# TensorE's order in the experts' layers: one unit at a time, or two by two

### Which function is being tuned?

```python
topk_vals, topk_idx = jax.lax.top_k(x @ gate_w + gate_b, 2)
topk_w = jax.nn.softmax(topk_vals, axis=-1)
h = relu(einsum('bsh,ehf->bsef', x, w1) + b1)            # up
expert_out = einsum('bsef,efh->bseh', h, w2) + b2        # down
sel = take_along_axis(expert_out, topk_idx[..., None], axis=2)
y = x + sum(topk_w[..., None] * sel, axis=2)
```

### What was edited?

The loop over the units steps by two. It issues two downs, then the first spread that they allow, then two ups, then the second spread if there is one. In L0, L1 and L3 every unit has a spread; in L2 an expert has two units, so a pair has one spread or none. What is computed is the same.

```diff
-                    for u in range(len(units)):
-                        c, e, n = units[u]
+                    for u in range(0, len(units), 2):
                         if u % NB == shared:
-                            add_biases(c)
+                            add_biases(units[u][0])
                         down(u)
-                        if e is not None and turn[u] % per == per - 1 and turn[u] // per + 2 < len(WIDE) * E:
-                            spread(turn[u] // per + 2)
-                        if u + ring + 1 < len(units):
-                            up(u + ring + 1)
+                        down(u + 1)
+                        spreads = [turn[k] // per + 2 for k in (u, u + 1) if k in turn and turn[k] % per == per - 1
+                                   and turn[k] // per + 2 < len(WIDE) * E]
+                        for s in spreads[0:1]:
+                            spread(s)
+                        for k in (u + ring + 1, u + ring + 2):
+                            if k < len(units):
+                                up(k)
+                        for s in spreads[1:2]:
+                            spread(s)
```

### What does the profiler show before the change?

One profiled execution on the slowest core, in us unless ns is written; L12 is line 12 of the kernel. 1 busy time (PEld: TensorE's weight loads), 2 busy tenths in 40 slices (PEclk: granted clock), 3 DMA queues, 4 the chain that ended last, 5 costly groups with the idle time before them and its releaser, 6 DMA issues. The chain is left out here.

```text
span 2831.5 us, 37161 instructions
## 1 busy us (share of the span) xinstructions
PE 2410.7 (85%) x12115; PEld 849.0 (30%) x12115; DVE 2368.6 (84%) x2441; ACT 1500.2 (53%) x2800; POOL 1942.2 (69%) x1479
## 2 busy tenths in 40 slices
PE   6888888888888888888888888977889897899898
PEld 2222222222222222222222222311563534532522
DVE  6999999999999999999999999999445556722556
ACT  4445454444454444555555456644565565655565
POOL 5999999999999999999999999999110002100000
PEclk8999999999999999999999999999999999999999
DMA  4222222232322222223222222331100005400000
GB/s 154 80 88 78 86 80 89 76 89 77 87 85 80 85 80 85 77 82 115 83 90 82 81 65 77 86 90 50 74 1 1 1 1 140 117 1 1 1 1 12
DMA packets 100170, 192.75 MB, mean 68 GB/s; under 512 B 16528, under 2 KB 49552, under 8 KB 99344
## 3 DMA queue, kind: packets, MB, share of 16 engines
q1 hardware_dynamic: 99984, 190.46, 22.5%
HBM read 159.13 MB, written 15.14 MB: 62 GB/s over the span
## 5 line engine op out<-in xcount | busy, mean ns | idle before, releaser
L636 POOL TENSOR_TENSOR ssm_weighed<-ssm_state,ssm_c_rep 128x750 f32<-128x750 f32 (+2 forms) x960 | 1358.7, 1433 | 82.3 <-DVE ssm_state L583 79.0
L531 ACT ACTIVATE work<-work,a_neg 128x750 f32<-128x750 f32 (+3 forms) x960 | 784.4, 818 | 685.9 <-PE work L335 679.3
L335 PE MATMUL work<-ssm_stack,ssm_weights 96*128 96x512 bf16 (+3 forms) x2867 | 717.5, 333 | 322.3 <-DVE ssm_state L583 306.1
L583 DVE TENSOR_TENSOR_SCAN ssm_state<-work,ssm_dbx 128x750 f32<-128x750 f32 (+2 forms) x576 | 902.9, 1594 | 11.5 <-ACT work L531 6.0
L385 PE MATMUL ysum<-ssm_weighed,ssm_weights 128*64 128x375 f32 (+1 forms) x3584 | 798.2, 524 | 0.0
L583 DVE TENSOR_TENSOR_SCAN ssm_state<-work,ssm_pool_dbx 128x750 f32<-128x750 f32 (+2 forms) x384 | 615.8, 1604 | 4.9 <-ACT work L533 4.0
L626 POOL TENSOR_TENSOR ssm_pool_dbx<-ssm_rows_in,ssm_b_rep 128x750 f32<-128x750 f32 (+2 forms) x384 | 547.1, 1425 | 28.5 <-DMA ssm_rows_in<-dx_rows 28.3
L566 DVE TENSOR_TENSOR ssm_dbx<-work,ssm_b_rep 128x750 f32<-128x750 f32 (+2 forms) x576 | 496.4, 862 | 18.4 <-PE work L335 18.1
L335 PEld LDWEIGHTS work<-ssm_stack,ssm_weights 96*128 96x128 bf16 x2867 | 182.5, 98 | 1081.5 <-DVE ssm_state L583 688.7
L385 PEld LDWEIGHTS ysum<-ssm_weighed,ssm_weights 128*64 128x64 f32 x3584 | 180.5, 137 | 284.2 <-issue 255.4
L484 ACT ACTIVATE ssm_part<-ysum 128x375 bf16<-128x375 f32 (+1 forms) x136 | 65.6, 483 | 123.0 <-PE ysum L329 123.0
(11 more groups left out here) (476 smaller groups left out, 2506.5 us busy)
## 6 DMA issues: line engine op xcount, KB each, us to landing
ssm_rows_in<-dx_rows SPq DMA_DIRECT2D x614, 187.5 KB, 3.3
ssm_stack<-ssm_part SPq DMA_DIRECT2D x144, 93.8 KB, 3.0
ssm_rows_in<-dx_rows SPq DMA_DIRECT2D x52, 187.0 KB, 3.3
ssm_rows_in<-dx_rows SPq DMA_DIRECT2D x102, 93.5 KB, 2.7
skewL<-atL2pad SPq DMA_DIRECT2D x16, 282.0 KB, 3.0
dx_rows<-ssm_delta_x SPq DMA_DIRECT2D x12, 375.0 KB, 2.5
atL2sh<-skewL SPq DMA_DIRECT2D x16, 280.5 KB, 3.6
skewL<-atL2pad SPq DMA_DIRECT2D x16, 267.3 KB
```

Of the source, the lines that this page charges most:

```text
L335: mm = pe.matmul(work[:, start + a:start + b], selector[:, 128 * (k % 16):128 * (k % 16) + 128], stack[gr.i % 2][k // 16][:, 2 * h + t, a: ...
L531: op = act.activation(later, later, ACT.Exp, scale=a_neg[:, PAIRS * gr.layer + k:PAIRS * gr.layer + k + 1])
L583: dve.tensor_tensor_scan(state[u % RING][:, 0:gr.width], work[:, at:at + gr.width], source[:, 0:gr.width], 0.0, ALU.mult, ALU.add).then_in ...
L636: pool.tensor_tensor(weighed[u % PAST][:, 0:gr.width], state[u % RING][:, 0:gr.width], repeated(c_rep, gr, h), ALU.mult).then_inc(weighed_ ...
```

### What were the times without the change?

| | us |
|---|---|
| time, median of 3 (lowest to highest) | 2836.61 (2836.4 to 2839.18) |
| the profiled execution: its own time, its span | 2833.43, 2831.5 |
| L0: first down to last sum, of this the tail | 2147.01 to 2195.10, tail from 2175.84 |
| L1: first down to last sum, of this the tail | 2279.3 to 2327.40, tail from 2308.13 |
| L2: first down to last matmul of the downs | 2520.86 to 2625.82, tail from 2613.82 |
| L3: first down to last sum, of this the tail | 2716.68 to 2817.47, tail from 2793.13 |
| L3, 2716.7 to 2816.5 (99.80 us): PE, DVE, ACT busy | 98.97, 61.85, 59.32 |

### Faster or slower?

| | before | after |
|---|---|---|
| time, median (lowest to highest), us | 2836.7 (2834.97 to 2839.18, 6 runs) | 2822.56 (2821.4 to 2835.44, 6 runs) |
| profiled execution's span, us | 2831.5 | 2820.1 |
| L0: first down to start of the last sum, us | 2147.0 to 2194.4: 47.4 | 2147.5 to 2194.7: 47.2 |
| L1 | 2279.3 to 2326.7: 47.4 | 2279.8 to 2326.9: 47.1 |
| L2 | 2520.9 to 2627.4: 106.5 | 2520.8 to 2619.9: 99.1 |

What follows compares the result with a forecast made beforehand. The prediction took TensorE to bound the stretch; 17 us saved on switches in 49 pairs less 5 us lost in the tails made 12 us less, 2824.5 us, range 2820 to 2830.

Steps and rivals of the forecast that it cites:

- 0.35 us a pair: Pairs with ups: switches between kinds of matmul fall away, 0.20 + 0.16 us a pair, 17 us over 49 pairs.
- TensorE bounds the stretches with ups: L3's loop: TensorE is busy for 98.97 of 99.80 us at full clock, the two other engines for some 60.
- The two savings: In each pair with ups: second up 0.84 us instead of 1.04, second down 0.83 instead of 0.99.
- The assumption that an up followed by a spread costs the same 1.04 as one followed by a down: In pairs with ups: up to spread was assumed to cost the same 1.04 us as up to down.
- the second up starts 0.84 us after the first: Two ups in a row: busy 1.95 us against 1.11 for one, so the second was said to start 0.84 after the first.
- The loss in the tails: Tails of L0, L1 and L3: the second spread waits for ScalarE to empty the one bank, 5 us more in all.
- The term that was too small: Tails of L0 and L1, 5 pairs each: to grow from 19.3 to about 20.5 us.
- The strongest way to the slower side: Second up waits for an activation needing the pair's first down; 1.09 us exposed in 49 pairs gives 2878 us; slower: chance 0.03.
- this slack: Before the second up would wait for the activation in a pair, about two thirds of a microsecond remain.
- The net of the loops: All four loops: 17 us gained in pairs with ups less 5 us lost in tails, 12 us less.

### Why was the prediction right, and which term was too small?

A unit is one block of 128 hidden features on one chunk of tokens: an up makes the hidden values, a down multiplies them by w2, a spread copies the gate weights to all partitions. The main cause of the outcome is that TensorE switches less often between these kinds of matmul. Two units of work used to be down, spread, up, down, spread, up, six switches; now a pair is two downs, a spread, two ups, a spread, four switches (in L2, with one spread for two units, five and three). One switch from a down and one from an up fall away in every pair. This was forecast as 0.35 us a pair, 17 us for the 49 pairs with ups; the pairs measured 4.34 against 4.69 us. With the pairs kept while there are ups and the old order behind them, the four blocks' loops (each from its first down to the start of its last sum) together took 283.8 against 301.4 us, 17.6 less.

That TensorE bounds the stretches with ups, busy 98.97 of 99.80 us in L3's loop, was right, although the profile names ScalarE's activation behind many idle gaps ahead of the downs. Those gaps belong to the weight-load row, which is idle while the matmuls before it run. With one token half of the activations left out, so that one took 0.68 us instead of 1.09, a unit still took 2.35 us and the whole 2834.6 against 2834.02 us.

The two savings were sized from one row each: a second up adds 0.84 us to the first, where an up by itself takes 1.04 to the next kind, and a second down was read as 0.83 instead of 0.99. The prediction took the 0.83 from rows of unequal width (496 columns for two downs, 500 for one); at 500 columns it is 1.90 - 1.06 = 0.84, so a pair saves 0.20 + 0.15 us. With only the ups paired the loops took 10.6 us less (forecast of this experiment 10.3), with only the downs paired 8.0 less (8.2). The assumption that an up followed by a spread costs the same 1.04 as one followed by a down held: 2743.03 - 2741.99 = 1.04 us with only the downs paired.

The prediction also says that the second up starts 0.84 us after the first. That is what it adds, and not when it starts. An up or a down is two passes of two matmuls each. After the change, narrow windows of the timeline show the later passes of a pair of downs, begun at 2738.64 us, and of a pair of ups, begun at 2740.78 (start us, busy us, what ran):

```profile
2739.11 0.59 PE L1400 MATMUL fL3out<-fL3g,late_weights 128*64 128x500 f32 x2
2739.53 0.59 PE L1400 MATMUL fL3out<-fL3g,late_weights 128*64 128x500 f32 x2
2739.95 0.59 PE L1400 MATMUL fL3out<-fL3g,late_weights 128*64 128x500 f32 x2
...
2741.31 0.59 PE L1376 MATMUL fL3hid<-xn,late_weights 64*128 64x500 f32 x2
2741.73 0.58 PE L1376 MATMUL fL3hid<-xn,late_weights 64*128 64x500 f32 x2
2742.14 0.58 PE L1376 MATMUL fL3hid<-xn,late_weights 64*128 64x500 f32 x2
```

The spread behind the ups starts at 2742.66 us. So the first of their four passes takes 0.53 us until the next starts, the last 0.52, and those between 0.42 or a little less. The spread behind the downs starts at 2740.47, and their passes take 0.47, 0.42, 0.42 and 0.52. So a switch costs about 0.1 us in the last pass of the old kind and 0.05 (down) to 0.1 (up) in the first pass of the new one. A unit that follows its own kind is spared both, and the second up starts 0.95 us after the first.

What tells the slow steps from the fast ones is the shape in which the weights lie in the array (64 rows x 128 columns for an up, 128 x 64 for a down, 96 x 128 for a spread). L3 shows it after the change, where bias matmuls follow a spread:

```profile
2742.66 0.39 PE L1384 MATMUL fL3weight_plain<-parts_T,xa 96*128 96x500 bf16 x1
2742.67 0.52 PEld L1410 LDWEIGHTS fL3weight_plain<-parts_T,fL3b_parts 96*128 96x128 bf16 x3
2742.88 0.80 PE L1410 MATMUL fL3weight_plain<-parts_T,fL3b_parts 96*128 96x500 bf16 x3
...
2743.61 0.20 PEld L1400 LDWEIGHTS fL3out<-fL3g,late_weights 128*64 128x64 f32 x4 [0.41 <-issue]
```

The bias matmul has the spread's shape and other weights: its weights are loaded 0.01 us after the spread has started, and it starts 0.22 us after the spread. An up, of another shape, starts 0.31 us after the spread (2740.47 to 2740.78), and its first load with it. The type is not what costs: from up to down, both float32, it is the same 1.04 us as from an up to the bf16 spread. Nor is it a wait on a semaphore, which the second up of a pair has as well. This comparison is of neighbours in one trace; a kernel that changes the shape and nothing else was not run. "TensorEngine Tiling (Array Packing)" of the Trainium skill says under Key Properties: "Changing tiling mode (not just tile) drains the TensorE". The trace fits with that, at the 0.1 us in the last pass; that the array is empty in between is not visible in it, as the ends of matmuls are modelled.

The loss in the tails, the stretches of the loops behind the last up, was forecast as 5 us: in L0, L1 and L3 two spreads follow each other with no up between, and the second waits for ScalarE's copy. The mechanism was right; 0.68 us of idle time stands before each second spread. With the tails put back to the old order the four loops were 6.4 us shorter than with the change, so the loss is 6.4. The term that was too small is that of L0 and L1: from first tail down to the end of the last sum 1.9 us each instead of 1.2 (19.3 to 21.2), while L3's 2.6 was nearly the 2.5 of the forecast (24.3 to 26.9). The tails of L0 and L1 hold the start of the third chunk with its three bias matmuls, and the pair with them took 3.83 us (2177.36 to 2181.19 in L0) against 3.21 for the pair before it; the sum for the new tail had only downs, spreads and the wait. L3's tail begins right behind its bias matmuls.

L2 has one spread a pair or none and so no such loss. Its 21 pairs were forecast to give 21 x 0.35 = 7.4 us and gave 7.4 (106.5 to 99.1 us), two thirds of the whole. L0 and L1 together gave only 0.5 us, the gain of their pairs being spent in their tails.

The strongest way to the slower side, a second up that waits for an activation which the pair's first down must release, did not happen: two ups take 1.95 us in the loop, as at L3's start with free banks. The activation in question ended at 2740.89 us and the second up started at 2741.73, 0.84 later; the prediction had put this slack at two thirds of a microsecond.

Forecast 2824.5 us, measured 2822.56. The net of the loops was forecast as 12 us and is 11.2 (301.4 to 290.2). That these are so close is in part luck: the gain was put too low (17 against 17.6) and so was the loss (5 against 6.4), and the two errors partly cancel. The medians also differ by 14.1 us, more than the loops account for.

### What carries over to other kernels?

Where an engine is busy throughout, the order of its instructions can still cost: take the start-to-start times of each kind after each kind, and if a kind is cheaper after itself, group the kinds as far as buffers allow. Go through the end of the loop apart, since a grouping that lives from work in between brings out a wait when that work has run out; here, going back to single units in the tails was worth 6.4 us of loops. And before a named releaser is believed, compare its end with the start of what waited: with the shorter activations the one that was named had ended 0.49 us before the weight load that was said to wait for it, and the idle time before that load was still 0.74 us.

### What did the runs show of the hardware?

The whole time is less steady than the loops, and in one stretch the traces show the granted TensorE clock behind it. Eight runs of the kernel that pairs units while there are ups and takes them singly behind that lie between 2808.18 and 2830.91 us, the fastest at a mean clock of 0.976, the slowest at 0.967 (the lowest mean clock, 0.965, belongs to one of 2826.59 us). That slowest one is the profiled one, and its window table (us, then busy time and instructions of PE, PEld, DVE, ACT, POOL, then PEclk, DMA share, GB/s) shows where 12 us of it went, in L1's attention, which no experiment touches:

```profile
2197.00:2217.00 20.00, 15.61 (x64) 9.07 (x62) 6.42 (x19) 10.81 (x28) 1.60 (x7) 0.95 0.00 1
2217.00:2237.00 20.00, 20.00 (x117) 13.82 (x113) 11.03 (x35) 7.97 (x34) 1.03 (x3) 0.50 0.00 1
2237.00:2257.00 20.00, 20.00 (x113) 13.90 (x112) 9.91 (x33) 8.10 (x33) 0.69 (x2) 0.53 0.00 0
```

The same stretch of the kernel after the change:

```profile
2196.00:2216.00 20.00, 15.96 (x62) 9.68 (x62) 6.57 (x20) 10.59 (x26) 1.60 (x7) 0.91 0.01 1
2216.00:2236.00 20.00, 18.83 (x173) 13.14 (x172) 14.84 (x50) 13.27 (x52) 1.37 (x4) 1.00 0.01 1
```

Both fall below full clock within the first 20 us, in which TensorE was idle for 4.4 and 4.0 us. In one the clock is back at 1.00 in the next 20 us. In the other it is 0.50, the 1.2 GHz level, in the next 20 us and 0.53 in the 20 us behind them, with TensorE busy for all 20.00 of 20.00 us in both and 117 matmuls recorded in place of 173. From the last sum of L0 to the first down of L1 it took 97.1 us against 85.1 after the change, 12 us, as much as the change itself is worth. Why the clock came back late in one execution and not in the other stays open. So the experiments are judged by the loops, at a clock of 1.00, and not by their whole times alone. Other stretches were not compared in this way, and how much of the 23 us between the eight runs is the clock's is not shown.

The loads of weights while matmuls of the same kind run were not expected either. After the change the weights of the second of two ups are loaded inside the ups' own matmuls:

```profile
2740.78 1.95 PE L1376 MATMUL fL3hid<-xn,late_weights 64*128 64x500 f32 x8
...
2741.31 0.19 PEld L1376 LDWEIGHTS fL3hid<-xn,late_weights 64*128 64x128 f32 x2 [0.23 <-issue]
2741.73 0.19 PEld L1376 LDWEIGHTS fL3hid<-xn,late_weights 64*128 64x128 f32 x2 [0.23 <-issue]
```

Those of a second down, whose two halves both use all 128 rows, are loaded at 2739.11 and 2739.53 us, inside the matmuls from 2738.64 to 2740.54. "TensorE: Matmul & The Clock Gate" of the Trainium skill says under The mechanism that a weight load overlaps with matmuls in flight only where the row group differs, and names beside it a load into the background weight buffer as another that runs ahead of them. For the downs no other row group is left, so the measurement decides against the "only"; which buffer these loads went to is not visible here.
